# Building eight window one-hots of the count matrix with one 16-bit comparison instead of eight

### Which function is being tuned?

```python
agg = jax.ops.segment_sum(x[src], dst, num_segments=N)
h = (1.0 + eps) * x + agg
h = jax.nn.relu(_batchnorm(h @ W1 + b1, g1, be1))
h = jax.nn.relu(_batchnorm(h @ W2 + b2, g2, be2))
return h + x
```

### Which lines change?

The eight comparisons of a round, each of the 16-bit column numbers with one key a partition, become one comparison of 8 x 392 = 3136 columns. Its first operand is the row of 392 column numbers, read again for each step; its second is the key of each step, read 392 times over with a step of zero in the innermost place. The keys are kept as 16-bit numbers instead of 32-bit ones, so that the copy of 32 keys at the start of each turn falls away, and PE waits once a round for the eight tiles instead of once for every four.

```diff
--- before.py
+++ after.py
@@ -200,7 +200,6 @@
         edge_tile = sb("edge_tile", [P, AG], I32)
         window8 = sb("window8", [P, AG])
         virtual = sb("virtual", [P, AG])
-        keyslot = sb("keyslot", [P, ARING])
         ungate = sb("ungate", [P, NB])
 
         def W(i):
@@ -336,9 +335,11 @@
         EDGES = AG * P
         dst_rows = work[:, spare:spare + EDGES].bitcast(I32)
         src_rows = arena[:, AR - EDGES:AR].bitcast(I32)
-        win_key, low_key = arena[:, 0:EDGES], arena[:, EDGES:EDGES + EDGES // 2].bitcast(F16)
+        win_key, low_key = (arena[:, a:a + EDGES // 2].bitcast(F16) for a in (0, EDGES))
         A0 = 2 * EDGES
         pair_hot = [arena[:, A0 + u * WC // 2:A0 + (u + 1) * WC // 2].bitcast(F16) for u in range(ARING)]
+        pair_hot8 = [arena[:, A0 + u * STRIDE * WC // 2:A0 + (u + 1) * STRIDE * WC // 2].bitcast(F16)
+                     .rearrange("p (t c) -> p t c", c=WC) for u in range(ARING // STRIDE)]
         low_hot8 = [hot[:, u * STRIDE * P // 2:(u + 1) * STRIDE * P // 2].bitcast(F16).rearrange("p (l t) -> p l t", t=STRIDE)
                     for u in range(ARING // STRIDE)]
         key_tmp = [arena[:, A0 + j * 512:A0 + (j + 1) * 512] for j in range(6)]
@@ -1196,7 +1197,8 @@
                     for j in range(STRIDE):
                         if j % 4 == 0:
                             pe.wait_ge(sem("has_room"), 2 * k + j // 4 + 1)
-                            pe.wait_ge(sem("pairs_hot"), 2 * k + j // 4 + 2)
+                        if j == 0:
+                            pe.wait_ge(sem("pairs_hot"), k + 2)
                         mm(psum[:, bass.ds(regs[j], WC)], low_hot8[u][:, :, j], pair_hot[u * STRIDE + j],
                            start=False, stop=True, skip_group_check=True).then_inc(sem("pair_summed"), 1)
 
@@ -1840,20 +1842,13 @@
             dve.sem_inc(sem("pair_summed"), ARING)
             dve.sem_inc(sem("pairs_hot"), 1)
             with dve.Fori(0, AROUNDS // 4) as i:
-                link.enter(i, 1)
-                dve.wait_ge(sem("pairs_hot"), 8 * i + 1)
-                then(v.tensor_copy(keyslot, win_key[:, bass.ds(i * ARING, ARING)]))
                 for u in range(4):
                     k = 4 * i + u
                     dve.wait_ge(sem("pair_summed"), STRIDE * k + STRIDE)
                     v.tensor_tensor(low_hot8[u], iota_l8, low_key[:, bass.ds(k * STRIDE, STRIDE)].unsqueeze(1)
                                     .to_broadcast([P, P, STRIDE]), ALU.is_equal)
-                    for j in range(STRIDE):
-                        q = u * STRIDE + j
-                        last = v.tensor_scalar(pair_hot[q], iota_w, keyslot[:, q:q + 1], None, ALU.is_equal)
-                        if j % 4 == 3:
-                            last.then_inc(sem("pairs_hot"), 1)
-            link.leave(AROUNDS // 4)
+                    v.tensor_tensor(pair_hot8[u], iota_w.unsqueeze(1).to_broadcast([P, STRIDE, WC]),
+                                    spread(win_key[:, bass.ds(k * STRIDE, STRIDE)], WC), ALU.is_equal).then_inc(sem("pairs_hot"), 1)
 
             parts3 = x1s.rearrange("p (b j f) -> p b j f", j=3, f=P)
             for c in range(NB // EC):
```

### What does the profiler show before the change?

How to read it: one execution, slowest core, us unless ns; L and a number is a source line. 1 busy time by engine, 2 the same in 40 slices (tenths; PEclk the granted TensorE clock), 3 DMA queues, 4 the chain that set the end, 5 groups by cost and what they waited for, 6 DMA issues and landing times.

```text
span 4192.1 us, 88403 instructions
## 1 busy us (share of the span) xinstructions
PE 3209.4 (77%) x21793; PEld 2205.5 (53%) x21794; DVE 3059.2 (73%) x10669; ACT 1255.4 (30%) x1913; POOL 1773.6 (42%) x1814
## 2 busy tenths in 40 slices
PE   5987888788788888888888844866666666599993
PEld 4764655556556566556655534754434444355551
DVE  3568887777777777777777775779999999733335
ACT  3640111111111111111111110229888988500005
POOL 3026777777777777777777752310000000000000
PEclk9998898888888888887788866559999999899996
DMA  5343333333333333343333400002222222454431
GB/s 149 122 163 89 112 112 112 111 112 112 112 112 112 113 111 112 112 113 112 111 113 111 126 22 4 0 0 107 115 115 107 115 115 115 176 215 202 189 148 31
DMA packets 169363, 465.48 MB, mean 111 GB/s; under 512 B 57023, under 2 KB 90281, under 8 KB 167032
## 3 DMA queue, kind: packets, MB, share of 16 engines
q0 software_dynamic: 82336, 223.26, 18.8%
q1 hardware_dynamic: 80722, 236.06, 14.7%
q10 hardware_dynamic: 6080, 4.19, 0.5%
HBM read 335.70 MB, written 130.13 MB: 111 GB/s over the span
## 4 chain that ended last, share of the span: by engine, by line
PE 27%; POOL 27%; DVE 23%; issue 14%; DMA 3%; DVEq 2%; ACT 2%; ACTq 1%; SPq 1%; POOLq 0%
POOL arena L619 27%; PE psum L1215 11%; DVE arena L1853 11%; PE psum L1200 3%; DVE work L1849 3%; PE psum L956 2%; PE psum L1072 2%; PE psum L1161 2%; PE psum L1024 1%; DVE work L1544 1%; DVE acc L1569 1%; DVEq L381 1%; PE psum L960 1%; PE psum L1154 1%; PE psum L1163 1%
## 5 line engine op out<-in xcount | busy, mean ns | idle before, releaser
L619 POOL DMA_INDIRECT arena<-kvtab,work x1664 | 1592.6, 957 | 728.4 <-issue 504.4
L693 ACT ACTIVATE work<-psum 128x784 f16<-128x784 f32 (+4 forms) x972 | 702.4, 738 | 509.2 <-PE psum L1013 323.5
L1024 PE MATMUL psum<-Qsplit,work 128*128 x5028 | 682.0, 251 | 139.2 <-DVE work L1584 75.8
L1072 PE MATMUL psum<-work 128*128 128x136 f32 x3360 | 716.3, 347 | 46.2 <-DVE acc L1569 30.1
L1200 PE MATMUL psum<-arena,work 128*128 128x392 f16 x2400 | 514.0, 346 | 276.5 <-DVE arena L1853 188.8
L1024 PEld LDWEIGHTS psum<-Qsplit,work 128*128 128x128 bf16 x5028 | 498.1, 100 | 328.7 <-issue 192.3
L1072 PEld LDWEIGHTS psum<-work 128*128 128x128 f32 x3360 | 551.8, 230 | 154.2 <-DVE acc L1569 119.4
L1853 DVE TENSOR_SCALAR arena<-arena,keyslot 128x392 f16<-128x392 f16 x2400 | 580.0, 314 | 0.0
L1200 PEld LDWEIGHTS psum<-arena,work 128*128 128x128 f16 x2400 | 319.8, 144 | 470.4 <-issue 451.9
L1569 DVE TENSOR_TENSOR acc<-psum,acc 128x136 f32 x1680 | 485.0, 289 | 107.1 <-PE psum L1072 62.7
L1584 DVE TENSOR_TENSOR work<-arena,psum 128x512 f32<-128x512 f32 x416 | 275.7, 680 | 332.6 <-DMA arena<-kvtab,work 303.9
(11 more groups left out here) (329 smaller groups left out, 2694.5 us busy)
## 6 DMA issues: line engine op xcount, KB each, us to landing
adj_d<-work SPq DMA_DIRECT2D x112, 784.0 KB, 3.3
work<-adj_d SPq DMA_DIRECT2D x8, 5488.0 KB, 16.1
arena<-adj_d SPq DMA_DIRECT2D x8, 5488.0 KB, 15.7
arena<-kvtab,work POOLq DMA_INDIRECT x1664
kvtab<-work SPq DMA_DIRECT2D x49, 512.0 KB, 2.6
list_d<-work SPq DMA_DIRECT2D x420, 4.5 KB
work<-reset_d SPq DMA_DIRECT2D x104, 64.0 KB
work<-rec_d SPq DMA_DIRECT2D x105, 56.0 KB
```

The lines of the kernel that those rows point to most:

```text
L619: return pool.indirect_dma_start(to, None, table, bass.IndirectOffsetOnAxis(ap=idx, axis=0))
L693: return act.activation(to, of, ACT.Copy, **kw)
L1024: last = mm(bank[Q_BANK[q]][:, j * P:(j + 1) * P], hotT[:, t * P:(t + 1) * P], Qsplit[:, bass.ds(regs[t] * (3 * P) + part * P, P)], start= ...
L1072: mm(bank[5 + t % RING // 2][:, t % 2 * 256:t % 2 * 256 + SUMW], hot_step((u + 1) % 2, t), rows3[:, t, 0:SUMW], start=True, stop=True).the ...
```

### What were the times without the change?

| | |
|---|---|
| time, median of 3 runs | 4205.75 us (4199.42 to 4206.56) |
| the profiled execution's own time | 4193.92 us |
| its span | 4192.1 us |
| DVE busy in the span | 3059.2 us (73%) |
| PE busy in the span | 3209.4 us (77%) |
| ACT busy in the span | 1255.4 us (30%) |
| the count matrix loop, L1200 on PE | 2828.5 to 3612.2 us |

### What happened to the run time?

The kernel now needs 9.5% more time.

With the change the kernel takes 4604.26 us (median of 4 runs, 4600.78 to 4605.52) against 4206.16 us before (4 runs, 4199.42 to 4208.78): 1.0948 times as long, 95% interval 1.0929 to 1.0967, or 398 us more. The profiled execution took 4600.78 us, with a span of 4599.0 us.

A forecast was written before the change was run, and what follows sets the result against it. DVE was taken to bound the count loop: 300 rounds of 3.95 us plus 75 turns of about 0.2 us make 1200 us against 787. 4205.75 + 413 = 4619 us; stated 4617, range 4585 to 4650.

The forecast's parts named there:

- The pace of a column: New DVE comparison in the count loop: a 16-bit key repeated innermost costs 1.04 ns a column, 3.41 us for 3136 columns.
- The row that the pace was read from: The instruction at L1776, taken as a 32-bit comparison with a repeated second operand: 512 columns in 691 ns.
- the argument of the pairs: In the new comparison, a key that stands still offers no pair of neighbouring elements to fetch at once, hence 1.04 ns.
- The round: DVE's round in the count loop: 0.61 us for the row one-hot plus 3.34 us for the comparison after overlap, 3.95 us.
- The loop's turns: Count loop: about 0.2 us for each of 75 turns, added to 300 rounds, giving 1200 us against 787.
- the 413 us of the sum: Count loop's growth from 787 to 1200 us, added in full to 4205.75 us, giving 4619 us.
- What lies on the path: All 413 us of loop growth delays the end, as the aggregation waits for the last windows; DVE stays the limit.
- The other side: Rival: the repeated key keeps 0.52 ns a column, ACT's copies set about 750 us, kernel 4169 us; chance of faster 0.05.

### Why was the prediction right?

The forecast was 4617 us, between 4585 and 4650; the kernel took 4604.26 us, against 4206.16 us before. The main cause of the 398 us is the pace of the new comparison: its key, repeated with a step of zero in the innermost place, makes it take 3408 ns a round, where the eight scalar comparisons took 1.86 us. The longer rounds add 441 us to the loop, and the turns, with their key copy gone, give back about 43.

- **The pace of a column.** The forecast said that a 16-bit key that stands still in the innermost place is compared at 1.04 ns a column, and that 3136 columns take 3.41 us. Measured: 3408 ns. That the repeat is the cause is shown by replacing the repeated key with an operand that advances, which left form and size alone (and the true counts out): the comparison fell to 1789 ns and the kernel to 4163.21 us, below the 4207.15 us of the kernel before in the runs beside it. Laying out the true keys so that they advance also gave 1785 ns. Eight small comparisons with a repeated key took 0.48 us each from start to start, against 3.34 us / 8 = 0.42 us for the same columns in one instruction, so neither length nor the re-read row is to blame. The reason that I gave, that a still key offers no pair of neighbours to fetch at once, fits all of this, but no run looks inside the fetch. The Trainium skill, "Vector Engine (DVE) Microarchitecture Reference", section 5.1, has one 16-bit element read 16 times by a two-source op at 1x, and a row read again and again at 2x; this case agrees with both, at 392 reads (1.04 ns a column) and with a row of 392 (0.52 ns).
- **The row that the pace was read from.** The forecast took the 1.04 ns from an instruction of 512 columns at 691 ns, called a 32-bit comparison with a repeated operand. It is a multiplication, its first operand lies in PSUM, and its row can't price the repeat, as a 32-bit comparison of the same kernel, with both operands advancing in SBUF, takes the same time (count, busy us, mean ns, idle before):

```profile
L1834 DVE TENSOR_TENSOR arena<-arena 128x512 f32<-128x512 f32 x4 | 2.8, 692 | 0.1
```

  What the row shows is the pace of 32-bit operands. That a 16-bit operand falls to just this pace when it is repeated innermost was carried by the argument of the pairs, not by a row of the kernel before; it came out to within 2 ns, and the row alone would have said the same had it been false.
- **What was given up for it.** The eight instructions removed were fast ones: 1.86 us a round for the same 3136 columns, 0.59 ns a column with all that an instruction costs on its own. The halved pace costs 300 x (3.41 - 1.79) = 486 us of DVE's time against the same comparison with an advancing operand. Merging eight comparisons of two tensors into one saved 141 us (with eight of them, the key repeated, a single run took 4744.87 us), but the kernel before had scalar comparisons, and from those there was far less to gain: the advancing comparison, 1.70 us from its start to that of the next instruction against their 1.86 us, saves 0.16 us a round, or 48 us of DVE's time.
- **The round.** The forecast was 0.61 + 3.34 = 3.95 us; the trace has 3.94 us.
- **The loop's turns.** This term was too large: 0.2 us for each of 75 turns, 15 us, on top of the rounds, an estimate that no row stood behind. The loop took 1180 us from PE's first product to its last, where 300 rounds of 3.94 us are 1182 us, and DVE was busy for 1184.71 of 1185 us. With the key copy and its waits gone, no pause between turns is left in the trace. This is most of the difference between the 413 us of the sum and the 398 us measured. (The sum gives 4619 us; where the 2 us to the stated 4617 come from is not said.)
- **What lies on the path.** The forecast put all of the loop's growth on the path, with PE below it even at twice its time, and ACT as well. They were: PE busy 616.31 and ACT 722.28 of 1185 us, and the part behind the loop kept its length (582 against 580 us). PE's signal once a round instead of twice, tried alone on the kernel before, changed nothing: 4205.65 us, ratio 0.9985 to 1.0005.
- **The other side.** For a comparison at 0.52 ns a column the forecast named 4169 us, with ACT's copies as the next limit. The kernel with the advancing operand took 4163.21 us, its DVE busy 706 and its ACT 700 of 746 us, and PE waited 152.6 us for banks that ACT had to copy out first. So one comparison at its best pace was worth 44 us here.

### What carries over to other kernels?

Before several instructions are merged into one, price both sides by the column: the fixed cost saved, and the pace that the merged form allows. In these runs DVE's 16-bit comparison of two tensors had its double pace (0.52 ns a column) where both operands advanced in the innermost place, and lost it (1.04 ns) where the second stood still there. Put the standstill into an outer place, and then look at who reads the result: the layout that gave DVE its pace back with the true keys made TensorE the limit, and that kernel took 5091.14 us. When a row of another form is to give the price of a repeat, look for the same form without it, since only the difference of the two prices it. And look at the next engine: here ACT was busy 702 of 787 us before the change, and the fast comparison gained 44 us before ACT's copies set the pace.

### What did the runs show of the hardware?

- A product of TensorE whose moving operand is 16-bit with a step of 8 numbers (16 bytes) took 0.695 us for 392 columns at a granted clock of 0.50, against 0.33 us packed at the same granted clock. The Trainium skill, "SBUF — State Buffer", section "Door 1: The DMA port swizzle", says that SBUF has lines of 16 bytes and that each access which crosses to a new line pays a penalty; a step of 16 bytes is that case, and the slower product agrees with it. The section also counts 8 numbers of bf16 as a stride that is free; at a step of 8 16-bit numbers this run measured a factor of 2.1. No other step was tried, so the lines are not shown to be the cause. One thing does not fit: the weight loads beside these products last 0.14 to 0.15 us, like those of the kernel with the change at a granted clock of 1.00, and not the 0.17 us of those at 0.50. Whether the products really ran at half the clock therefore stays open; against the packed 0.17 us from start to start at full clock, their 0.695 us is a factor of 4.
- In that kernel, with the step in the innermost place, PE was busy 1668.02 of the loop's 1673 us, and still the granted clock stayed at 0.50. It was 0.53 in the 238 us before the loop, and did not rise. With packed reads it was 0.98 in the kernel before (PE busy 513.28 of 787 us) and 0.78 with the change (616.31 of 1185 us), where PE worked in bursts with a wait for DVE in each round. Whether the slow reads themselves keep the clock low was not tried.
- Recorded durations of short DVE instructions can overlap: in the kernel with eight repeated-key comparisons the median was 1282 ns, but they started every 0.48 us. The starts tell the pace.
